# Filler transposes on TensorE in three places of a fused attention and mixture-of-experts kernel

## The chip, the cores and the metric

The kernel runs on one core of one Trainium2 chip. The metric is the time of one execution on the device in microseconds (us), taken as the median over runs. Below, PE is TensorE (PEld its weight loads), ACT ScalarE, DVE VectorE, POOL GpSimd and SP the engine that issues most DMAs. A program "block" gives each engine its own list of instructions; at the end of a block all engines meet.

## What is computed

16 sequences of 224 rows by 512 are normalised, attend to a context of 750 keys by 384 with 8 heads of 64, and are added to their input. A routed feed-forward with 8 experts follows: each token goes to its two best experts, and an expert takes at most 1120 tokens.

```
def _L0_xattn_ref(x, context, mask, W_q, W_k, W_v, W_o, b_o):
    q = (x @ W_q).reshape(b, n, HEADS, DIM_HEAD)
    k = (context @ W_k).reshape(b, j, HEADS, DIM_HEAD)
    v = (context @ W_v).reshape(b, j, HEADS, DIM_HEAD)
    sim = jnp.einsum('bihd,bjhd->bhij', q, k) * scale
    attn = jax.nn.softmax(jnp.where(mask[:, None, None, :], sim, max_neg), axis=-1)
    out = jnp.einsum('bhij,bjhd->bihd', attn, v).reshape(b, n, INNER)
    return out @ W_o + b_o

def _L0_ffn_ref(x, Wr, W1, W2):
    probs = jax.nn.softmax(xf.astype(jnp.float32) @ Wr, axis=-1)
    topk_probs, topk_experts = jax.lax.top_k(probs, TOP_K)
    for e in range(N_EXPERTS):
        vals, idx = jax.lax.top_k(g_masked, cap)
        h = jax.nn.relu(xf[idx] @ W1[e]) @ W2[e]
        y = y.at[idx].add(g[:, None] * h)
    return y.reshape(B, S, D)

x = x + _L0_xattn_ref(_layernorm(x), ctx_768, mask, ...)
x = x + _L0_ffn_ref(_layernorm(x), ...)
```

## The kernel before

Every operand of a product is kept as two fp32r parts, a high part (`_hi`, written by ACT) and the rest (`_lo`, written by DVE), and a product is three matmuls: hi by hi, lo by hi, hi by lo. So what PE makes goes to ACT, then to DVE, before PE may use it.

The program has five stages in order of time.

1. `preamble` starts the loads of the first rows (`x_sb`) and of the first context (`c_sb`), builds the 128x128 identity `ident`, and computes a flag that says whether the mask allows the short form of the attention. Every engine loads that flag and branches on it (line L1901). With these inputs the branch goes to `attention_short`.
2. The prologue of `attention_short` goes through `PRO_ORDER`: `fc0` to `fc2` transpose the context, 4 transposes each (L754), `fx0` to `fx3` the normalised rows, 4 each (L750), `k0` projects the keys of the first head pair in 9 matmuls of 384 columns and `q0` its queries in 12 of 448 (both L727). ACT and DVE split each result, and between them the weights that arrive (`w_hi` L533, `w_lo` L643); DVE also makes the statistics of the first rows (L601).
3. The attention runs over 8 pairs of sequences. The order of each engine's steps in a pair is a list written by hand (`PE_FIRST` for the first pair, `PE_STEPS`, `PE_END` behind the last). `s` is a step of scores (L799), `t` turns probabilities (L808), `o` multiplies by the values, `wo` is the output projection of one of four row tiles (12 matmuls of 512 columns, L727), `tt` turns that tile behind its second layer norm (4 transposes, L778), `lg` makes the router's logits (L782) and `lt` turns them (L836). DVE adds the residual (L630), makes the statistics and applies the norm (`xn`, L638); POOL computes 1/sqrt between the two.
4. `router`: DVE selects the two experts of each token and counts. PE counts over partitions (L1288) and computes positions (L1184, L1185).
5. `experts`: DVE builds one-hot tables (L1578) from which PE makes the first list of rows (`early_product`, L1772, 8 groups of 4 matmuls); the rows are gathered by DMA and turned (L1734), and then 24 blocks of expert products run (`hidden` and `output`, L1720) till the end, with PE nearly always busy.

PE's instructions wait only on semaphores of what they read and of the PSUM bank that they write. The banks of `proj` steps are `psJ0` and `psJ1` in turn: each step waits until the one two places before it is read. `psS1` is the second bank of scores, `psY0` the first bank of the experts' results.

Of the kernel before, what the change touches and what calls it, by code (L numbers as in the profile page):

```python
# [16 lines left out]
F32 = mybir.dt.float32  # L17
# [39 lines left out]
def wait_unless_first(engine, sem, value):  # L57

    if not isinstance(value, int) or value > 0:
        engine.wait_ge(sem, value)  # L60


def held(engine, passed, sem, value):
# [106 lines left out]
def order(text):  # L170

    named = []
    for word in text.split():
        kind = word.rstrip("-0123456789")
        named.append((kind, int(word[len(kind):])))
    return named
# [43 lines left out]
""")  # L220


PE_END = order("""
    o-4 t-3 t-2 o-3 o-2 t-1 wo0 o-1 wo1 wo2 tt0 wo3 tt1 tt2 tt3 lg0 lt0
""")
ACT_END = order("""
    t-3 t-2 o-4 o-3 o-2 t-1 o-1
""")
# [33 lines left out]


PRO_ORDER = order("fc0 fc1 fc2 fx0 fx1 fx2 fx3 k0 q0")
SPLIT_AT = {("fx", 0): "wk", ("k", 0): "wq", ("q", 0): "wv"}


# [19 lines left out]
def attention_short(nc, T, A):  # L287

    with ExitStack() as ctx:
# [430 lines left out]
        def _(pe):  # L720
            ident = T["ident"]
# [63 lines left out]
            def iteration(p, prev, nxt):  # L785
                for kind, i in pe_steps(prev, nxt):
# [16 lines left out]
                    elif kind == "t":  # L803
                        pe.wait_ge(normed, NU * p + i + 1)
                        if not early:
                            pe.wait_ge(pt_lo, NU * p + i - 1)
                        for it in range(2):
                            mm = nc.tensor.transpose(psT[i % 2][:, it * R:(it + 1) * R], P[:, i // 2 % 4, it, keys_a(half(i))], ident[0:R, 0:R])  # L808
                        if h:
                            for it in range(2):  # L810
                                mm = nc.tensor.transpose(psT[i % 2][:, S + it * R:S + (it + 1) * R],
                                                         P[:, i // 2 % 4, it, KA:2 * KA], ident[0:R, 0:R])
                        mm.then_inc(t_mm, 1)
                    elif kind == "o":
                        pe.wait_ge(pt_lo, NU * p + i + 1)
                        if i == 0:
                            pe.wait_ge(proj_done, last_of(p, prev, nxt, ("v", 0)))
                        if i == 1:
                            pe.wait_ge(proj_done, last_of(p, prev, nxt, ("v", 1), ("v", 2)))
                        if i == 2:  # L820
                            pe.wait_ge(proj_done, last_of(p, prev, nxt, ("v", 3)))
                        if i % 2 == 0 and (prev or i >= 4):
                            pe.wait_ge(o_lo, NU // 2 * p + i // 2 - 1)
                        out = psO[(i // 2) % 2][:, 0:S]
                        mm = product(out, lambda k, c: va[k][:, b, hp, h * DH:h * DH + 128], lambda k, c: pT[k][:, i % 2, 0:S], 1,
                                     first=h == 0, last=False)
                        if h:
                            mm = product(out, lambda k, c: vb[k][:, hp, b, :, :], lambda k, c: pT[k][:, i % 2, S:2 * S], 1, first=False)
                            mm.then_inc(o_mm, 1)
                    elif kind in RINGED:  # L830
                        proj(p, prev, nxt, kind, i, p + 2)
                    elif kind == "lt":
                        out = bank(p, prev, nxt, "lg", 0)
                        held(pe, passed, lg_copied, p)
                        for t in range(TP):
                            mm = nc.tensor.transpose(out[0:R, TP * R + t * E:TP * R + (t + 1) * E], lgT[:, t * R:(t + 1) * R], ident[0:E, 0:E])  # L836
                        mm.then_inc(lg_t, 1)

            for kind, i in PRO_ORDER:
                if kind == "q":  # L840
                    pe.wait_ge(zeros, 6)
                proj(None, False, True, kind, i, 1)
            iteration(0, False, True)
            pe.wait_ge(T["b_in"], 32)
            with pe.Fori(1, NPAIR - 1) as p:
# [342 lines left out]
def router(nc, T, A):  # L1188

    with ExitStack() as ctx:  # L1190
# [11 lines left out]
        steps_i, steps, signs = sb("steps_i", [R, LEVELS], I32), sb("steps", [R, LEVELS]), sb("signs", [R, NBLK, LEVELS])  # L1202
        over_step, signed = sb("over_step", [R, E, LEVELS]), sb("signed", [R, NBLK, E, LEVELS])
        extra = sb("extra", [R, NBLK, E])
        ps = ctx.enter_context(nc.psum_tensor("count_ps", [128, 512], F32))
        iotas, consts, step, counted, counts = sem("iotas"), sem("consts"), sem("step"), sem("counted"), sem("counts")
        marks, placed, tables = sem("marks"), sem("placed"), sem("tables")
        block = ctx.enter_context(nc.Block())
# [1 line left out]
        @block.sync  # L1210
        def _(sp):
            for pair in range(EARLY):
                load_pair(sp, T, A, 0, pair)
            sp.wait_ge(T["dump_cleared"], 16 * CAPT)
# [68 lines left out]

        @block.tensor
        def _(pe):
            pe.wait_ge(consts, 5)
            pe.wait_ge(counts, 1)
            nc.tensor.matmul(ps[0:R, 0:E], T["ones_m"][:], cnt[:], start=True, stop=True).then_inc(counted, 1)  # L1288
            positions(pe, nc, T, marks, placed)
            pe.wait_ge(placed, 1)  # L1290
# [123 lines left out]
def experts(nc, T, A):  # L1414

    with ExitStack() as ctx:  # L1416
# [299 lines left out]
        def _(pe):  # L1716
# [94 lines left out]
            def more(n):  # L1811
                return nc.values_load(T["more"][0:1, n:n + 1], engines=(mybir.EngineType.PE,), min_val=0,
                                      max_val=1, skip_runtime_bounds_check_because="it is a comparison's result")

            for q in range(GROUPS):
                early_product(q)
            for c in range(DCH):
# [115 lines left out]
```

## Time and profile before

| | us |
|---|---|
| median of 3 runs (lowest, highest) | 2024.39 (2023.88, 2026.37) |
| the profiled execution | 2027.68 |
| its span, first to last instruction | 2026.0 |
| PE busy in the span | 1940.2 (96%) |
| prologue, up to the first scores | 35.5 |
| end of the logits | 541.5 |
| first expert product | 579.9 |

Reading it: times in rows are us from the start of the span. A page of the profile cuts the span into 40 slices. The granted clock is the share of 2.4 GHz that PE got: 1.00 or 0.50. Matmuls are pipelined, so the time that one takes from the next is the distance between their starts; the duration in a row is longer, and of a group of n it is n-1 distances and one duration.

### The profile page before, as it was taken

How to read it: one execution, taken by the hardware profiler on the slowest of the kernel's cores; microseconds unless marked ns; L12 is line 12 of the kernel's file. 1: busy time of each engine (PE TensorE's matmuls, PEld its weight loads, DVE VectorE, ACT ScalarE, POOL GpSimd, SP SyncE). 2: the span in 40 equal slices, each digit the busy share in tenths (PEclk: the TensorE clock that was granted, in tenths of full speed). 3: DMA queues.
4: the chain of work that ended last, by engine and by line, in shares of the span. 5: the costliest groups of instructions: out<-in, count | busy, mean ns of one | idle time of the engine just before them, and what ended most of it. 6: DMA issues, size and time to landing. Idle time of an engine off the chain costs nothing.

```text
span 2026.0 us, 30188 instructions
## 1 busy us (share of the span) xinstructions
PE 1940.2 (96%) x11419; PEld 1722.4 (85%) x11419; DVE 1000.5 (49%) x2471; ACT 715.7 (35%) x1928; POOL 476.6 (24%) x560
## 2 busy tenths in 40 slices
PE   5999999999679999999999999999999999999997
PEld 4888888888468889998898889888988888889896
DVE  5888888887574362243224323522343353236221
ACT  4866667766222151122112211421232142124111
POOL 2555455555311111011101110211101020111101
PEclk9999999999769999999999999999999999999999
DMA  7131223311233162034103400521242143115102
GB/s 213 36 89 55 70 53 89 89 55 54 79 135 93 23 190 47 1 101 129 30 2 94 136 21 13 157 72 32 51 134 62 15 135 94 32 28 160 31 7 26
DMA packets 96316, 148.40 MB, mean 73 GB/s; under 512 B 8608, under 2 KB 50096, under 8 KB 96160
## 3 DMA queue, kind: packets, MB, share of 16 engines
q1 hardware_dynamic: 80288, 109.41, 17.1%
q0 software_dynamic: 15872, 36.71, 10.1%
q8 instruction: 123, 2.02, 0.4%
q14 instruction: 33, 0.27, 0.0%
HBM read 110.70 MB, written 35.39 MB: 72 GB/s over the span
## 4 chain that ended last, share of the span: by engine, by line
PE 70%; DVE 1%; issue 1%; POOL 0%; POOLq 0%; ACT 0%; DVEq 0%
PE psH L1720 34%; PE psY L1720 32%; PE psY L1759 2%; PE psX L1734 2%; PE psI L1782 1%; DVE w_lo L1135 0%; PE psI L1772 0%; POOL out_dram L1504 0%; DVE hT_lo L1694 0%; POOLq L1416 0%; ACT hT_hi L1534 0%; PE psI L1788 0%; DVE moves L1570 0%; DVE onehot L1578 0%; DVE slot_tile L1655 0%
## 5 line engine op out<-in xcount | busy, mean ns | idle before, releaser
L1694 DVE SCALAR_TENSOR_TENSOR hT_lo<-psH,hT_hi 128x384 fp32r<-128x384 f32 (+1 forms) x384 | 209.7, 546 | 869.1 <-ACT hT_hi L1534 529.3
L1534 ACT ACTIVATE hT_hi<-psH 128x384 fp32r<-128x384 f32 (+1 forms) x384 | 185.2, 482 | 1065.1 <-PE psH L1720 1065.1
L1720 PE MATMUL psH<-xgT_hi,w_hi 128*128 128x256 f32 (+3 forms) x1536 | 477.2, 311 | 9.0 <-issue 8.2
L1720 PE MATMUL psH<-xgT_lo,w_hi 128*128 128x256 f32 (+3 forms) x1536 | 475.1, 309 | 3.7 <-issue 3.7
L1720 PE MATMUL psH<-xgT_hi,w_lo 128*128 128x256 f32 (+3 forms) x1536 | 476.2, 310 | 2.1 <-issue 2.1
L1720 PE MATMUL psY<-w_hi,hT_hi 128*128 128x512 f32 (+1 forms) x921 | 371.7, 404 | 1.5 <-DVE hT_lo L1694 1.5
L1720 PE MATMUL psY<-w_lo,hT_hi 128*128 128x512 f32 (+1 forms) x921 | 362.5, 394 | 0.0
L1720 PE MATMUL psY<-w_hi,hT_lo 128*128 128x512 f32 (+1 forms) x921 | 362.3, 393 | 0.0
L1720 PEld LDWEIGHTS psH<-xgT_hi,w_hi 128*128 128x128 f32 x1536 | 291.0, 189 | 37.1 <-issue 20.1
L1720 PEld LDWEIGHTS psH<-xgT_lo,w_hi 128*128 128x128 f32 x1536 | 291.3, 190 | 16.4 <-issue 1.5
L1720 PEld LDWEIGHTS psH<-xgT_hi,w_lo 128*128 128x128 f32 x1536 | 291.0, 189 | 2.6 <-issue 2.6
L1493 POOL DMA_INDIRECT xg<-xn_rows,gid x72 | 71.3, 991 | 856.8 <-PE psX L1734 457.7
L1720 PEld LDWEIGHTS psY<-w_hi,hT_lo 128*128 128x128 f32 (+1 forms) x921 | 171.4, 186 | 41.1
L1504 POOL DMA_INDIRECT out_dram<-ys,sid x72 | 113.4, 1575 | 394.7 <-DVE ys L1626 380.1
L1720 PEld LDWEIGHTS psY<-w_lo,hT_hi 128*128 128x128 f32 (+1 forms) x921 | 172.5, 187 | 27.2 <-issue 1.6
L1720 PEld LDWEIGHTS psY<-w_hi,hT_hi 128*128 128x128 f32 (+1 forms) x921 | 172.2, 187 | 24.4 <-DVE hT_lo L1694 0.2
L1135 DVE TENSOR_TENSOR w_lo<-stage,w_hi 128x512 fp32r<-128x512 f32 x256 | 164.8, 686 | 2.0 <-ACT w_hi L1130 1.9
L1130 ACT ACTIVATE w_hi<-stage 128x512 fp32r<-128x512 f32 x256 | 146.5, 625 | 27.8 <-DMA stage<-in_L_ffn_W_dram 27.7
L475 POOL TENSOR_TENSOR rsum<-ssum,minus_one 112x2 f32<-112x2 f32 x128 | 92.7, 724 | 151.4 <-ACT probs L543 151.1
L543 ACT ACTIVATE probs<-probs,nmax 112x192 f32<-112x192 f32 x256 | 113.4, 447 | 11.5 <-DVE nmax L654 11.3
L477 POOL TENSOR_TENSOR probs<-probs,rsum 112x384 f32<-112x384 f32 x128 | 107.1, 837 | 10.0
L654 DVE CUSTOM_DVE_ANT_0 probs<-psS,mask_bias 112x192 f32<-112x192 f32 x256 | 79.5, 350 | 6.1 <-PE psS L799 4.0
(229 smaller groups left out, 2854.1 us busy)
## 6 DMA issues: line engine op xcount, KB each, us to landing
stage<-in_L_ffn_W_dram SPq DMA_DIRECT2D x128, 512.0 KB, 4.6
x_sb<-in_x_dram SPq DMA_DIRECT2D x8, 896.0 KB, 5.6
x_res<-in_x_dram SPq DMA_DIRECT2D x8, 896.0 KB, 5.5
out_dram<-x_res SPq DMA_DIRECT2D x8, 896.0 KB, 4.8
xn_rows<-xn SPq DMA_DIRECT2D x8, 896.0 KB, 4.8
c_sb<-in_ctx_dram SPq DMA_DIRECT2D x8, 384.0 KB, 6.1
c_sb<-in_ctx_dram SPq DMA_DIRECT2D x32, 96.0 KB, 5.7
out_dram<-zrow SPq DMA_DIRECT2D x9, 256.0 KB, 4.4
```

The costliest lines, as they stand in the source:

```text
L475: nc.gpsimd.tensor_tensor(rsum[:, i % 4, :], ssum[:, i % 4, :], T["minus_one"][0:R, :], ALU.pow).then_inc(recip, 1)
L477: nc.gpsimd.tensor_tensor(probs(i), probs(i), rsum[:, i % 4, :].unsqueeze(2).to_broadcast([R, 2, NKEY]), ALU.mult).then_inc(normed, 1)
L543: e = nc.scalar.activation(probs(i)[:, it, :], probs(i)[:, it, :], ACT.Exp, bias=nmax[:, i % 4, it:it + 1], scale=-1.0, accum_out=ssum[:, ...
L654: s = nc.vector.tensor_tensor_reduce(out=probs(i)[:, it, :], in0=psS[i % 2][0:R, it * NKEY:(it + 1) * NKEY], in1=mb[:, b, mask_order(half( ...
L1130: nc.scalar.activation(piece(T, 0, pair, j), staged(T, pair, j), ACT.Copy).then_inc(T["w_hi_done"], 1)
L1135: engine.tensor_tensor(piece(T, 1, pair, j), staged(T, pair, j), f32(piece(T, 0, pair, j)), ALU.subtract).then_inc(T["w_lo_done"], 1)
L1493: nc.gpsimd.indirect_dma_start(out=xg[0:m, t, :], out_offset=None, in_=A["xn2"], in_offset=bass.IndirectOffsetOnAxis(ap=gid[e % 2][0:m, c: ...
L1504: nc.gpsimd.indirect_dma_start(out=A["out"], out_offset=bass.IndirectOffsetOnAxis(ap=sid[e % 2][0:m, c:c + 1].bitcast(U32), axis=0), in_=y ...
L1534: h = nc.scalar.activation(hT[0][:, f % 2, 0:m], psH[f % 2][:, 0:m], ACT.Relu)
L1694: h = nc.vector.scalar_tensor_tensor(out=hT[1][:, f % 2, 0:m], in0=psH[f % 2][:, 0:m], scalar=0.0, in1=f32(hT[0][:, f % 2, 0:m]), op0=ALU. ...
L1720: mm = nc.tensor.matmul(out, stationary(a, c), moving(b, c), start=first and c == chunks[0] and j == 0, stop=last and c == chunks[-1] and ...
L1734: mm = nc.tensor.transpose(psX[c % 2][:, at:at + m], xg[0:m, t, c * 128:(c + 1) * 128], T["ident"][0:m, 0:m])
```

## The change

A new function `turn_over` transposes the identity matrix into a PSUM bank that nobody reads at that time, so many times as it is told. Nothing waits for these transposes, and they wait for nothing. They are put in

- the prologue: 22 ahead of `fc0`, 4 ahead of `fc2`, 7 ahead of `fx0`, 4 ahead of `fx2`, 2 ahead of `k0`, 3 ahead of `q0`, and 16 behind `q0`, ahead of the first scores;
- the list `PE_END` behind the last pair: 6 ahead of `wo2`, 10 ahead of `tt1`, 4 ahead of `tt2`, 5 ahead of `lg0`;
- the router: 48 at the start of PE's part; and 16 at the start of PE's part of `experts`.

```
+def turn_over(nc, T, out, times):
+    for _ in range(times):
+        nc.tensor.transpose(out, T["ident"][:], T["ident"][:])
...
-PE_END = order("""
-    o-4 t-3 t-2 o-3 o-2 t-1 wo0 o-1 wo1 wo2 tt0 wo3 tt1 tt2 tt3 lg0 lt0
-""")
+PE_END = order("o-4 t-3 t-2 o-3 o-2 t-1 wo0 o-1 wo1 x6 wo2 tt0 wo3 x10 tt1 x4 tt2 tt3 x5 lg0 lt0")
...
 PRO_ORDER = order("fc0 fc1 fc2 fx0 fx1 fx2 fx3 k0 q0")
+IDLE = {("fc", 0): 22, ("fc", 2): 4, ("fx", 0): 7, ("fx", 2): 4, ("k", 0): 2, ("q", 0): 3}
...
+                    elif kind == "x":
+                        turn_over(nc, T, psS[1][:, 0:128], i)
...
             for kind, i in PRO_ORDER:
                 if kind == "q":
                     pe.wait_ge(zeros, 6)
+                turn_over(nc, T, psS[1][:, 0:128], IDLE.get((kind, i), 0))
                 proj(None, False, True, kind, i, 1)
+            turn_over(nc, T, psS[1][:, 0:128], 16)
             iteration(0, False, True)
...
+        ps, idle = [ctx.enter_context(nc.psum_tensor(n, [128, 512], F32)) for n in ("count_ps", "idle_ps")]
...
         def _(pe):
+            turn_over(nc, T, idle[:, 0:128], 48)
             pe.wait_ge(consts, 5)
             pe.wait_ge(counts, 1)
...
+            turn_over(nc, T, psY[0][:, 0:128], 16)
             for q in range(GROUPS):
                 early_product(q)
```

On PE, the start of the prologue before; `L719` is the branch that ends the jump into `attention_short`, `L754` are the context's transposes and `L750` those of the rows.

```order
L719 UNCONDITIONAL_BRANCH
L754 MATMUL psJ0<-ident,c_sb 128x128 x4
L754 MATMUL psJ1<-ident,c_sb 128x128 x4
L754 MATMUL psJ0<-ident,c_sb 128x128 x4
L750 MATMUL psJ1<-ident,x_sb 128x112 x4
L750 MATMUL psJ0<-ident,x_sb 128x112 x4
```

The same place on PE in the changed kernel, where `L66` is the line of `turn_over`:

```order
L724 UNCONDITIONAL_BRANCH
L66 MATMUL psS1<-ident 128x128 x22
L759 MATMUL psJ0<-ident,c_sb 128x128 x4
L759 MATMUL psJ1<-ident,c_sb 128x128 x4
L66 MATMUL psS1<-ident 128x128 x4
L759 MATMUL psJ0<-ident,c_sb 128x128 x4
L66 MATMUL psS1<-ident 128x128 x7
L755 MATMUL psJ1<-ident,x_sb 128x112 x4
```

The 22 transposes stand behind the jump, between it and the first context transpose; nothing else changed its place.

On PE, the end of the last pair's tail and the router before (`L778` turns the row tiles, `L782` the logits, `L1288` the count, `L1184` and `L1185` the positions):

```order
L778 MATMUL psJ0<-ident,xn2 128x112 x4
L778 MATMUL psJ1<-ident,xn2 128x112 x4
L778 MATMUL psJ0<-ident,xn2 128x112 x4
L782 MATMUL psJ1<-x2T,wr 8x448 x4
L836 MATMUL psJ1<-ident,lgT 112x8 x4
...
L1288 MATMUL count_ps<-cnt,ones_m 112x8
L1184 MATMUL psI<-xg,after 112x256
L1185 MATMUL psI<-xg,ones_m 112x256
```

The same place in the changed kernel:

```order
L66 MATMUL psS1<-ident 128x128 x10
L783 MATMUL psJ0<-ident,xn2 128x112 x4
L66 MATMUL psS1<-ident 128x128 x4
L783 MATMUL psJ1<-ident,xn2 128x112 x4
L783 MATMUL psJ0<-ident,xn2 128x112 x4
L66 MATMUL psS1<-ident 128x128 x5
L787 MATMUL psJ1<-x2T,wr 8x448 x4
L843 MATMUL psJ1<-ident,lgT 112x8 x4
...
L66 MATMUL idle_ps<-ident 128x128 x48
L1298 MATMUL count_ps<-cnt,ones_m 112x8
```

The fillers stand between steps whose order among themselves is the old one; no other engine's list changed.

## Rows read from the trace of the kernel before

**Rows 1.** The page: the granted clock in 40 slices, in tenths.
```profile
PEclk9999999999769999999999999999999999999999
```

**Rows 2.** One line's instructions: count, duration ns min/median/max, first and last start.
```profile
L1901 PEldq COMPARE_BRANCH  x1: 5177/5177/5177, 6.1 to 6.1; - x1
...
L754 PE MATMUL psJ<-ident,c_sb x12: 421/421/477, 11.3 to 15.8; 128*128 128x128 f32 x12
```

**Rows 3.** Timeline, PE, prologue: start, us, line, tile, shape, count [idle before <-releaser].
```profile
11.29 1.97 PE L754 MATMUL psJ<-ident,c_sb 128*128 128x128 f32 x8 [7.45 <-issue]
...
20.84 1.75 PE L750 MATMUL psJ<-ident,x_sb 112*128 112x112 f32 x8 [1.11 <-DVE xT_lo L596]
...
27.09 0.71 PE L727 MATMUL psJ<-xT_hi,w_hi 128*128 128x448 f32 x1 [0.70 <-DVE w_lo L643]
...
35.48 0.50 PE L799 MATMUL psS<-k,q_hi 128*112 128x192 f32 x1 [3.63 <-DVE q_lo L596]
```

**Rows 4.** Timeline, ACT and DVE, prologue.
```profile
12.45 0.60 ACT L512 ACTIVATE cT_hi<-psJ 128x512 fp32r<-128x512 f32 x1 [5.08 <-PE psJ L754]
...
14.40 1.25 DVE L596 TENSOR_TENSOR cT_lo<-psJ,cT_hi 128x512 fp32r<-128x512 f32 x2
...
22.46 1.37 DVE L596 TENSOR_TENSOR xT_lo<-psJ,xT_hi 128x448 fp32r<-128x448 f32 x2 [1.14 <-ACT xT_hi L510]
```

**Rows 5.** Busy time by stretch: us, PE, PEld, DVE, ACT, POOL (instructions), clock, DMA.
```profile
27.00:31.65 4.65, 4.56 (x12) 3.80 (x12) 3.08 (x6) 2.13 (x5) 0.00 (x0) 1.00 1.09 258
...
35.10:38.40 3.30, 2.92 (x14) 2.92 (x15) 0.97 (x5) 0.00 (x0) 0.00 (x0) 0.50 1.08 325
...
69.20:72.60 3.40, 2.34 (x19) 1.97 (x19) 3.35 (x11) 3.01 (x11) 1.77 (x3) 1.00 0.00 0
...
516.40:519.70 3.30, 3.30 (x15) 2.93 (x14) 1.02 (x2) 0.90 (x2) 3.30 (x4) 0.50 0.03 5
...
536.90:540.20 3.30, 3.30 (x5) 0.53 (x4) 0.00 (x0) 0.00 (x0) 0.00 (x0) 0.50 0.64 223
...
543.70:550.70 7.00, 0.00 (x0) 0.03 (x1) 6.59 (x15) 2.19 (x4) 2.08 (x24) 0.50 0.87 300
...
1752.00:1755.30 3.30, 3.30 (x11) 2.74 (x10) 1.09 (x3) 0.61 (x2) 1.75 (x2) 0.50 1.02 142
```

**Rows 6.** Timeline, PE, at a granted clock of 1.00.
```profile
40.73 0.39 PE L727 MATMUL psJ<-xT_hi,w_hi 128*128 128x448 f32 x1
...
42.99 0.37 PE L727 MATMUL psJ<-xT_hi,w_lo 128*128 128x448 f32 x1
...
70.39 0.66 PE L754 MATMUL psJ<-ident,c_sb 128*128 128x128 f32 x4 [0.25 <-DVE k L596]
...
504.50 2.42 PE L782 MATMUL psJ<-x2T,wr 128*8 128x448 f32 x6
...
531.71 0.55 PE L778 MATMUL psJ<-ident,xn 112*128 112x112 f32 x4
```

**Rows 7.** Timeline, DVE and PE, the last pair's tail.
```profile
533.57 1.12 DVE L684 COPY x2T<-psJ 128x448 f32<-128x448 f32 x2
...
534.61 0.53 DVE L638 TENSOR_SCALAR xn<-x_res,mv,rs 112x512 f32<-112x512 f32 x1
...
536.67 4.86 PE L782 MATMUL psJ<-x2T,wr 128*8 128x448 f32 x8 [0.81 <-DVE x2T L684]
```

**Rows 8.** Timeline, PE and DVE, router and start of the experts.
```profile
550.70 0.51 PE L1288 MATMUL count_ps<-cnt,ones_m 112*112 112x8 f32 x2 [8.02 <-DVE cnt L1252]
552.00 1.19 PE L1184 MATMUL psI<-xg,after 112*112 112x256 f32 x2 [0.78 <-DVE xg L1177]
552.98 1.06 PE L1185 MATMUL psI<-xg,ones_m 112*112 112x256 f32 x2
...
559.88 7.27 PE L1772 MATMUL psI<-early_ids,onehot 112*128 112x10 f32 x32 [5.84 <-DVE onehot L1578]
...
560.93 0.69 DVE L1578 TENSOR_TENSOR onehot<-iota,slot_row 112x512 fp32r<-112x512 f32 x1 [0.51 <-PE psI L1772]
```

More of the change, by code:

```diff
@@ L60, in wait_unless_first, with turn_over @@
         engine.wait_ge(sem, value)
+def turn_over(nc, T, out, times):
+    for _ in range(times):
+        nc.tensor.transpose(out, T["ident"][:], T["ident"][:])
 def held(engine, passed, sem, value):
@@ L220 @@
 """)
-PE_END = order("""
-    o-4 t-3 t-2 o-3 o-2 t-1 wo0 o-1 wo1 wo2 tt0 wo3 tt1 tt2 tt3 lg0 lt0
-""")
+PE_END = order("o-4 t-3 t-2 o-3 o-2 t-1 wo0 o-1 wo1 x6 wo2 tt0 wo3 x10 tt1 x4 tt2 tt3 x5 lg0 lt0")
 ACT_END = order("""
@@ L264 @@
 PRO_ORDER = order("fc0 fc1 fc2 fx0 fx1 fx2 fx3 k0 q0")
+IDLE = {("fc", 0): 22, ("fc", 2): 4, ("fx", 0): 7, ("fx", 2): 4, ("k", 0): 2, ("q", 0): 3}
 SPLIT_AT = {("fx", 0): "wk", ("k", 0): "wq", ("q", 0): "wv"}
@@ L831, in iteration @@
                         proj(p, prev, nxt, kind, i, p + 2)
+                    elif kind == "x":
+                        turn_over(nc, T, psS[1][:, 0:128], i)
                     elif kind == "lt":
@@ L841, in _ @@
                     pe.wait_ge(zeros, 6)
+                turn_over(nc, T, psS[1][:, 0:128], IDLE.get((kind, i), 0))
                 proj(None, False, True, kind, i, 1)
+            turn_over(nc, T, psS[1][:, 0:128], 16)
             iteration(0, False, True)
@@ L1204, in router @@
         extra = sb("extra", [R, NBLK, E])
-        ps = ctx.enter_context(nc.psum_tensor("count_ps", [128, 512], F32))
+        ps, idle = [ctx.enter_context(nc.psum_tensor(n, [128, 512], F32)) for n in ("count_ps", "idle_ps")]
         iotas, consts, step, counted, counts = sem("iotas"), sem("consts"), sem("step"), sem("counted"), sem("counts")
@@ L1285, in _ @@
         def _(pe):
+            turn_over(nc, T, idle[:, 0:128], 48)
             pe.wait_ge(consts, 5)
@@ L1813, in more @@
                                       max_val=1, skip_runtime_bounds_check_because="it is a comparison's result")
+            turn_over(nc, T, psY[0][:, 0:128], 16)
             for q in range(GROUPS):
```

## The prediction, made before the changed kernel ran

> **What bounds the kernel now.** I read the page first. PE is busy for 96% of the span, and its granted clock is full in all slices but three [rows 1]; behind the router it is the expert products that set the time, and the change touches none of them. What it can move is the time ahead of them: the prologue, where PE waits for splits by ACT and DVE, the last pair's tail, and the router. Second came the busy time by stretch with the granted clock. It stands at 0.50 (1.2 GHz) from 35.1 to 38.4 while PE works all the time, again at 516.4, at 536.9 and at 1752.0, for 3.3 us each, and from 543.7 up to 588, the whole of the router, where PE does nothing for 7 us [rows 5]. Each of these falls stands behind a stretch in which PE waited, and each rise behind one in which it worked without a pause.
>
> The clock column reads 1.00 ahead of 35, but the distances between starts do not. The 12 matmuls of q0, from 27.09 on [rows 3], are 4.56 us of work, 0.38 each [rows 5]; 12 of the same shape that start from 40.73 to 42.99 are 2.26 / 11 = 0.205 apart [rows 6]. So q0 ran at half clock, and so did all ahead of it. That is the third view: the timeline of PE, ACT and DVE from 0 to 45, with the wait ahead of each row. It holds the point on which I decide. PE's wait of 7.45 us ahead of fc0 [rows 3] is not free time for PE's list: its branch into the block takes 5.18 us, from 6.06 to 11.24 [rows 2], and PE can run nothing of the block until it is over. The page calls the wait "issue", and fc0 starts 0.05 us behind the branch.
>
> **The unit.** At half clock 8 transposes take 1.97 us of which the last one's own 0.42 [rows 3, 2]: 1.55 / 7 = 0.22 us each. At full clock four take 0.66 or 0.55 with the last one's whole length in it [rows 6]; I take half of 0.22, 0.11.
>
> **Prologue, the 22 ahead of fc0.** They stand behind the branch, so fc0 moves by 22 x 0.22 = 4.8 us at half clock, or 4.2 if the clock rises behind the first 16 or so (16 x 0.22 + 6 x 0.11). What hides it: ACT's split of fc0 is there at 12.45 + 0.60 = 13.05, and DVE comes to it at 14.40 [rows 4], so 1.35 us are covered. DVE's list is in order: the rows' norm, the weights' splits and x's splits stand behind cT_lo, so DVE moves by 2.4 (with the rise, fc0's own four being 0.4 shorter) to 3.5 us (without), and up to q0 all goes by DVE.
>
> **Prologue, what a full clock gives back.** DVE waits 1.14 us for the second two row transposes [rows 4], which take PE 1.75 us [rows 3]; at full clock about half of the wait goes, 0.55. k0 is not on the path: q0 waits for DVE's weights. q0 itself: 12 x (0.38 - 0.205) = 2.1 us; I take 2.0, since the level may not hold through k0's wait. From the first scores at 35.48 on [rows 3] PE works 2.92 of 3.30 us at half clock [rows 5]; at full that is half, 1.6 given back, and the first pair starts so much earlier. Sum of the prologue: +2.4 - 0.55 - 2.0 - 1.6 = -1.75 us.
>
> **The other fillers there** fit the waits in which they stand. The tightest is 3 ahead of q0, 3 x 0.22 = 0.66 in a wait of 0.70; 4 ahead of fx2 are 0.88 in 1.11; the 16 ahead of the scores 3.5 in 3.63 [rows 3]. I cost them at nothing; the cover is DVE's work, which also moves later by the 22. Were a fifth of it gone, they would cost some 0.5 us together.
>
> **Tail.** Six ahead of wo2 stand where PE has no wait: 6 x 0.11 = +0.66, in full, as wo3 waits for wo2's residual. Ten ahead of tt1 and four ahead of tt2 are 1.5 us; DVE first copies tt1 and tt2 at 533.57, 1.9 us behind the last of wo3, and then applies the norm at 534.61 [rows 7, 6], so I put 0.2 on the path. Five ahead of the logits are 0.55 in a wait of 0.81 [rows 7]: nothing. In return the logits run at full clock: they took 4.86 us, most at 0.50 [rows 7, 5]; six of the same at full clock take 2.42 [rows 6], so eight about 3.2: -1.65. Sum -0.8.
>
> **Router and first list.** PE's wait up to the count is 8.02 us [rows 8], some 7.4 of it in the router's block. The 48 take 48 x 0.11 = 5.3 us at full clock, 10.6 at half, and 34 at half would fit. Coming from logits at full clock I take the first, nothing added. The positions took 552.00 to 554.04 at half [rows 8]; at full 1.0 less, on the path, since DVE waits for them; but PE would be idle again for the last 2 us ahead of the count, so -0.6. The 16 of the experts' block take at most 3.5 us of a wait of 5.84 [rows 8]: nothing. The first list, 7.27 us for 32 matmuls, waits on PE: DVE needs 0.69 for each of 8 tables [rows 8], so a full clock could give 7.27 - 8 x 0.72 = 1.5 at most; I take half, -0.7, because a 10-column matmul leaves most of PE idle. The bounds are 0 and -1.5. From the gather on (7 us without PE work and without fillers) all is as before.
>
> **The sum** against the profiled execution: -1.75 - 0.8 - 0.6 - 0.7 = -3.85, 2027.7 to 2023.8. That execution is 3.3 us above the median of 2024.39. Two of its half-clock stretches, at 516.4 and 1752.0 [rows 5], each cost half of 3.3 us, which is that difference: where the clock falls is not the same in every run. So a median run has less to win back, in q0 and in the logits above all, while the costs (2.4 and 0.86) stay. I carry some six tenths of the gain: -2.4, which is **2022.0 us**, and 2019.5 to 2026 for this case alone. It is 0.12%, within what a measurement of this kernel can tell from no change, about 0.2%, or 4 us.
>
> **Do transposes lift the clock?** In the stretch from 69.2 to 72.6 PE was busy 2.34 of 3.40 us, the four context transposes at 70.39 among it, and the clock stayed at 1.00 [rows 5, 6]; the stretch behind it was at 1.00 too. So they seem to hold the level; no row shows a rise from transposes alone, since the rises at 38.4, 519.7, 540.2 and 1755.3 all stand behind matmuls. The Trainium skill ("TensorE: Matmul & The Clock Gate", Part 4: PE-mode transpose) says that the full clock does not engage for transpose mode, because it does not count as PE-busy the same way. By it the fillers are pure cost, the first rival below; the trace speaks against it for holding and is silent for rising.
>
> **Rivals.**
>
> *The fillers do not lift or hold the clock (slower).* Place: the 22 and the router's 48. DVE moves by 3.5 us in the prologue and nothing comes back; the 48 take 10.6 us for 7.4, +3.2; the tail +0.86. Sum +7.6: 2032.0. It decides when the granted clock is still 0.50 behind the 22 and behind the 48. For it: no rise from transposes in the trace. Against: the stretch at 69.2. Chance 0.15.
>
> *They hold a level but do not raise one.* The 22 cost 3.5; q0 runs at half as before; the 16 ahead of the scores hold the level to which q0 brought it, -1.6; tail -0.8; router about 0. Sum about +1: 2025.5. Chance 0.18, no change that can be measured.
>
> *The branch of 5.18 us is long only in this execution, or only under the profiler.* Then PE is in its block at 6.1, the loads of the context set fc0, and the 22 are covered; the 2.4 us of cost fall away and the clock is up before fc0, so the transposes and splits gain another 0.5. Against 2022.0 that is 2019.0. For it: the other engines pass the same branch in under 0.1 us; against: DVE too starts its first row only at 11.5, though it is ready earlier, and transfers fill the DMA queues all that time. Chance 0.17, faster.
>
> *The forecast*: 0.50, with a tail below 2020.3 of 0.06 and above 2028.4 of 0.02.
>
> **How the numbers follow.** Faster by over 0.2% (below 2020.3): 0.16 of the third rival and 0.06: 0.22. Slower by over 0.2% (above 2028.4): 0.14 of the first rival and 0.02: 0.16. The rest, 0.62, is within 0.2%. The range runs from 2018.0, where the third rival and the full sum with all bounds lie, to 2028.5, which leaves out the first rival's 0.15 and little else.
>
> **What the changed kernel's profile would show.** Right: the branch still ends near 11.2; fc0 starts at 15.4 to 16.0; DVE's first cT_lo is 2.4 us later or more; the starts of q0 are 0.205 apart; the first scores start at 34 to 35.5, hardly earlier than 35.48; the clock is 1.00 through the logits and the positions take 1.0 us. Wrong: fc0 at 11.3 to 12 (third rival); q0's starts 0.38 apart and the clock at 0.50 behind 48 fillers, with the count later than DVE's cnt (first rival); or PE waits in the expert products that have moved by more than 2 us.

## The result

The changed kernel takes 2016.65 us, median of 6 runs (2016.13 to 2018.78), beside 2025.02 us for the kernel before in 6 runs of the same session (2023.88 to 2028.0). The ratio is 0.9957, with a 95% interval of 0.9947 to 0.9967: faster by 0.43%, 8.4 us. In the experiments below, too, the ratio is the one on record; it is not the quotient of the two medians beside it and differs from that by up to 0.1%, 2 us. The forecast was 2022.0 us with a range of 2018.0 to 2028.5, so the time lies outside the range, on the fast side. The experiments put the greater part of that down to something the prediction did not look at. The transposes, where they stand in TensorE's list, make all the code behind them move, and that alone is worth some 9 us here. What they do by running is worth 3.4 us (1.6 to 5.5) with the experts' code at its old place, near the 2.4 us of the forecast, and at its new place 0 to 2 us, which the intervals can't tell from nothing.

### The profile after, up to the router

The page shows a span of 2015.5 us and a granted clock that is below 9 tenths in one slice, where [rows 1] has two (a 7 and a 6; the prediction's "all slices but three" is a misreading, on which no term of its sum rests):

```profile
PEclk9999999999979999999999999999999999999999
```

TensorE's branch into the attention block (line 1901 before, 1912 now), in the view of one line's instructions, as [rows 2]:

```profile
L1912 PEldq COMPARE_BRANCH  x1: 5980/5980/5980, 6.1 to 6.1; - x1
```

The prologue on PE, as in [rows 3] (start, us, line, tile, shape, count, idle before); L66 is the line that issues the fillers:

```profile
12.10 4.64 PE L66 MATMUL psS<-ident 128*128 128x128 f32 x22 [8.07 <-issue]
16.58 1.04 PE L759 MATMUL psJ<-ident,c_sb 128*128 128x128 f32 x8
...
29.43 0.44 PE L732 MATMUL psJ<-xT_hi,w_hi 128*128 128x448 f32 x1 [1.39 <-issue]
...
31.73 0.36 PE L732 MATMUL psJ<-xT_hi,w_lo 128*128 128x448 f32 x1
31.94 1.91 PE L66 MATMUL psS<-ident 128*128 128x128 f32 x16
35.73 0.34 PE L804 MATMUL psS<-k,q_hi 128*112 128x192 f32 x1 [1.89 <-DVE q_lo L601]
```

and DVE's first split of the context, which [rows 4] has at 14.40:

```profile
17.85 1.29 DVE L601 TENSOR_TENSOR cT_lo<-psJ,cT_hi 128x512 fp32r<-128x512 f32 x2 [3.78 <-ACT cT_hi L517]
```

The 22 start behind the branch, as forecast, and take 4.64 us, 0.21 us each: half clock. The eight transposes of fc0 right behind them take 1.04 us, against 1.97 in [rows 3]: full clock. The 12 matmuls of q0 start 0.205 us apart (29.43 to 31.73), at full clock too. But the first scores start at 35.73, against 35.48 before: what the clock gave back, the 22 had taken.

Busy time by stretch, as [rows 5]: us, PE, PEld, DVE, ACT, POOL (instructions), granted clock, DMA.

```profile
36.90:40.10 3.20, 3.20 (x13) 3.20 (x13) 1.15 (x6) 0.76 (x2) 0.00 (x0) 0.50 1.06 335
516.00:519.50 3.50, 2.81 (x19) 2.38 (x19) 1.82 (x4) 1.26 (x3) 3.42 (x4) 1.00 0.00 0
...
552.30:559.00 6.70, 4.08 (x18) 3.68 (x19) 4.87 (x22) 0.77 (x2) 0.00 (x0) 0.50 0.01 4
559.10:562.30 3.20, 2.68 (x20) 2.34 (x20) 2.72 (x6) 0.00 (x0) 0.00 (x0) 1.00 0.00 0
562.50:586.20 23.70, 12.36 (x49) 10.99 (x49) 18.23 (x40) 4.10 (x9) 5.98 (x6) 0.50 0.45 153
...
1752.00:1755.30 3.30, 3.30 (x23) 3.03 (x23) 0.99 (x4) 0.60 (x2) 0.00 (x0) 1.00 0.00 0
```

The stretch at half clock behind the first scores is still there, 1.8 us later. Those at 516.4, 536.9 and 1752.0 of [rows 5] are gone, and the one from 543.7 to 588 has shrunk to 552.3 to 559 and 562.5 to 586.

The tail and the router on PE, as [rows 7] and [rows 8]:

```profile
524.63 0.82 PE L66 MATMUL psS<-ident 128*128 128x128 f32 x6
...
537.01 3.17 PE L787 MATMUL psJ<-x2T,wr 128*8 128x448 f32 x8 [0.26 <-DVE x2T L689]
...
541.90 5.43 PE L66 MATMUL idle_ps<-ident 128*128 128x128 f32 x48 [0.58 <-PEq L294]
549.41 0.33 PE L1298 MATMUL count_ps<-cnt,ones_m 112*112 112x8 f32 x2 [2.08 <-DVE cnt L1261]
550.71 0.69 PE L1193 MATMUL psI<-xg,after 112*112 112x256 f32 x2 [0.96 <-DVE xg L1186]
551.23 0.59 PE L1194 MATMUL psI<-xg,ones_m 112*112 112x256 f32 x2
...
558.60 1.24 PE L1782 MATMUL psI<-early_ids,onehot 112*128 112x10 f32 x8 [0.33 <-DVE onehot L1588]
```

The logits take 3.17 us for 4.86, the 48 fillers 5.43 us at full clock and inside the wait, and the positions are done 1.11 us behind their start where they took 2.04.

### The profile after, in the expert products

Lining up the same matmuls of the two traces gives where the time went. At the end of the attention (522 us) the changed kernel is 0.5 us ahead. At 626 us it is 1.9 us ahead, at 697 us 4.6, at 1056 us 5.2, at 1350 us 7.8, at 1567 us 9.8, at 1995 us 10.5. More than eight of the 10.5 us arise behind 626 us, where both kernels do the same work with the same instructions.

The view of the waits says what TensorE had less of. PE, 586 us to the end; engine, tile, line, what ended the wait: us in total, times, longest. The kernel before:

```profile
PE psH L1720 <- issue: 11.8, 17, 2.5
PE psY L1720 <- DVE hT_lo L1694: 1.5, 1, 1.5
PE psH L1720 <- DVE w_lo L1135: 0.8, 1, 0.8
PE psI L1782 <- DVE onehot L1578: 0.3, 1, 0.3
```

The changed kernel:

```profile
PE psH L1730 <- issue: 7.0, 11, 1.4
PE psI L1792 <- DVE onehot L1588: 0.3, 1, 0.3
```

14.4 us of waits have become 7.3. Five waits of the kernel before are over 1 us long (9.0 us together), two of the changed kernel (2.7 us). Of the 8 us, 7.1 are such waits, and 1.7 are the 3.3 us at half clock at 1752.0 of [rows 5]; they stand right behind the longest but one of the waits, 2.09 us up to 1751.30.

### What these waits are

"Issue" says only that no engine and no transfer of data was waited for. One of them close up, in the kernel before: the branch in the experts' loop (line 1826), in the view of one line's instructions from 634 to 642 us,

```profile
L1826 PEldq COMPARE_BRANCH  x1: 3552/3552/3552, 634.2 to 634.2; - x1
```

then PE's timeline over the same time,

```profile
637.78 0.41 PE L1720 MATMUL psH<-xgT_hi,w_hi 128*128 128x320 f32 x1 [0.17 <-issue]
...
638.32 0.31 PE L1720 MATMUL psH<-xgT_hi,w_hi 128*128 128x320 f32 x1
641.13 0.30 PE L1720 MATMUL psH<-xgT_lo,w_hi 128*128 128x320 f32 x1 [2.50 <-issue]
```

and the DMA queues from 638.3 to 641.1 us (queue, kind: packets, MB, share):

```profile
q8 instruction: 1, 0.02, 2.9%
```

The branch lasts 3.55 us, from 634.2 to 637.7, covered to within 0.17 us by matmuls that were issued ahead of it. Four matmuls follow. Then nothing is issued for 2.5 us, and in that time one packet of 16384 bytes arrives on the queue whose kind is "instruction"; it ends at 639.7, and 1.43 us later PE goes on. TensorE's program comes in such pieces, 108 of them from 586 us to the end, in this kernel and in the changed one.

In the changed kernel the same branch and the same matmuls, in the same two views:

```profile
L1837 PEldq COMPARE_BRANCH  x1: 3371/3371/3371, 632.4 to 632.4; - x1
```

```profile
636.36 0.31 PE L1730 MATMUL psH<-xgT_hi,w_hi 128*128 128x320 f32 x1
636.51 0.31 PE L1730 MATMUL psH<-xgT_lo,w_hi 128*128 128x320 f32 x1
```

The branch lasts 3.37 us, about as long, and the fifth matmul starts 0.15 us behind the fourth. The branch is not what differs. What differs, by the theory, is how much of the piece in which it lands is left before the next one is needed. In the trace a filler is two instructions, a weight load and a matmul. At 256 instructions in a piece, as the Trainium skill has it in the section named below, 128 fillers are one piece; e4 and e2 bear that period out. No trace shows an address, so where a branch lands in its piece is worked out from counts and not seen.

The packet stands ahead of the wait's end everywhere: in the 14 profiles of this study PE has 146 waits of more than 0.3 us behind 586 us, and every one ends between 1.17 and 1.63 us behind the end of an instruction packet. With one packet in some 13 us, chance would have put about one in thirty there. The Trainium skill ("Runtime: NRT & Kernel Launch", Instruction fetch mechanics) says the same of the mechanism: instructions come in blocks of 16 KiB, 256 instructions, that are fetched ahead in order, and a taken branch whose target is not among those present has to wait for a fetch. It calls the cost of passing from block to block mostly hidden. By these traces it is hidden except near a branch: all 146 waits begin within 3.2 us behind the end of one or while one lasts, and they are up to 2.7 us long.

### The profile page after: what moved, and what is told of

Its sections match the earlier page's. It is cut to its first block, busy times and chain, and to the rows that moved or that the text cites. A ratio compares the mean times of both kernels' runs of the same rounds, so it can differ in the third digit from the quotient of the medians.

```text
span 2015.5 us, 30481 instructions
## 1 busy us (share of the span) xinstructions
PE 1946.9 (97%) x11566; PEld 1731.6 (86%) x11566; DVE 1000.8 (50%) x2471; ACT 715.5 (36%) x1928; POOL 476.7 (24%) x560
## 4 chain that ended last, share of the span: by engine, by line
PE 70%; DVE 1%; issue 1%; POOL 0%; POOLq 0%; ACT 0%; DVEq 0%
PE psH L1730 34%; PE psY L1730 32%; PE psY L1769 2%; PE psX L1744 2%; PE psI L1792 1%; DVE w_lo L1144 0%; PE psI L1782 0%; POOL out_dram L1514 0%; DVE onehot L1588 0%; POOLq L1426 0%; PE psI L1798 0%; DVE moves L1580 0%; DVE slot_tile L1665 0%; DVE ys L1663 0%; DVE psH L1678 0%
```

## The experiments

Two theories. **Place:** the 147 transposes are also 294 instructions, which stand in TensorE's program ahead of the experts' code and move it; that move makes the gain behind 626 us, and it would come without running one of them. **Running:** the fillers, by the clock or by when the experts start, make the gain there too. To tell them apart, transposes are put where they are never executed: at the end of the general attention, which this input skips (e1 to e8), or in the block between router and experts, which it skips too (e9 to e12). These texts call the first the address theory. In them, waits behind 585 us are counted as 14.3 in the kernel before and 7.6 in the changed one, 0.1 or 0.3 from the views above.

**e1, moved by 147, nothing run.** The kernel before, with, at the end of TensorE's list in the general attention:

```diff
                     mm.then_inc(made, 1)
+            for _ in range(147):
+                nc.tensor.transpose(ps[0][:, 0:128], ident[:], ident[:])
```

> The kernel before, with 147 identity transposes (a load and a matmul each, 294 instructions) added to PE's list of attention_general, which these inputs never run: nothing more is executed, but all of PE's code behind that list lies 294 instructions further on. Theory (the address): PE stalls in the expert products, 14.3 us of waits of its own behind 585 us before and 7.6 us after the change, come from loading code of 16 KB pieces, and their length depends on where a branch lands in a piece; then this kernel shows the 7.6 us and gains most of what the changed kernel gained, -5 to -8 us against before. Rival (the clock): the changed kernel is faster because of its fillers at work; then this one is the same as before within 1.5 us, with 14 us of waits.

Measured: 2018.52 us beside 2027.47, ratio 0.9954 (0.9941 to 0.9967). That is 9.3 us, somewhat more than the 5 to 8 expected, and all of the changed kernel's gain, with no added instruction executed. The waits behind 586 us are 7.3 us, two of them over 1 us, as in the changed kernel.

**e2, all 147 run, the code moved on to a whole number of pieces.** The changed kernel with 109 that never run, so that the experts' code stands 256 fillers, two pieces, behind where it was:

```diff
+            for _ in range(109):
+                nc.tensor.transpose(ps[0][:, 0:128], ident[:], ident[:])
```

> The changed kernel with 109 more transposes in the list that is never run: with its 147 fillers PE's code of the experts is moved by 256 x 2 = 512 instructions, or 32 KB at 64 bytes each, two pieces of 16 KB exactly, so it lies in the pieces as before. Address: the waits behind 585 us are back at about 14 us and the time is 2021 to 2024, what the prediction's sum gave. Clock: 2016 to 2018, as the changed kernel.

Measured: 2024.92 us beside 2027.47, ratio 0.9983 (0.9973 to 0.9992), 0.9 us above the range expected. Most of the gain is gone though every filler runs. The waits of the kernel before are back, at the same branches (PE, 586 us to the end):

```profile
PE psH L1732 <- issue: 12.2, 16, 2.5
PE psY L1732 <- issue: 1.1, 1, 1.1
PE psH L1732 <- DVE w_lo L1146: 0.7, 1, 0.7
PE psI L1794 <- DVE onehot L1590: 0.3, 1, 0.3
```

This run is also the fillers' own worth, at the old place: 0.17%, 3.4 us, interval 1.6 to 5.5. In its profile the gain was 3.4 us at 597 us; part of that went again in a stretch at half clock that begins at 637.0, within the 2.5 us wait (635.45 to 637.99), and is twice as long as the one at 1752.0 of [rows 5], which e2 does not have (busy time by stretch):

```profile
636.95:643.75 6.80, 5.76 (x17) 4.99 (x18) 1.09 (x3) 0.60 (x2) 3.04 (x2) 0.51 0.86 108
```

**e4, moved by 128, nothing run.** As e1, with `range(128)`: one whole piece.

> The kernel before with 128 transposes (256 instructions, 16 KB, one piece) in the list that is never run. Address, if only the place within a piece of 16 KB counts: as before within 1.5 us, waits behind 585 us at about 14 us. If any move of the code helps: as the kernel with 147. Clock: as before.

Measured: 2026.65 us, ratio 0.9993 (0.9984 to 1.0001), waits 13.6 us, five over 1 us. A whole piece does nothing that the interval can tell. So it is not that code was added, nor how far it moved.

**e3, without the 22.** The changed kernel, the 22 taken out of the prologue and put where they never run:

```diff
-IDLE = {("fc", 0): 22, ("fc", 2): 4, ("fx", 0): 7, ("fx", 2): 4, ("k", 0): 2, ("q", 0): 3}
+IDLE = {("fc", 2): 4, ("fx", 0): 7, ("fx", 2): 4, ("k", 0): 2, ("q", 0): 3}
```

> The changed kernel without the 22 fillers ahead of fc0; 22 transposes stand in the list that is never run, so the experts' code lies as in the changed kernel. By the prediction's step the 22 delay DVE by 2.4 to 3.5 us and are not covered, since they stand behind PE's branch; their removal lets fc0 start at about 12 and gives the first scores at 32.5 to 34 and 2 to 3 us against the changed kernel, unless the clock then stays at half through q0, which takes 2.0 of it back (0 to 1 us in all). Rival (the 22 are what lifts the clock for the whole prologue): slower than the changed kernel by 1 us or more.

Measured: 2015.11 us, ratio 0.9934 (0.9921 to 0.9947), against 0.9957 and 0.9948 for the changed kernel in its two sessions. By these the 22 cost 0.14 to 0.23%, 2.8 to 4.7 us; but each ratio has an interval of 2.0 to 2.7 us on each side, and no session has both kernels, so the times alone show this weakly. The prologue's rows, further below, show it better.

**e5, the changed kernel once more,** in the session of the next three.

> The changed kernel once more, so that it stands beside the parts on one chip. It gained 8.4 us on the kernel before. Theory now: 8 to 9 us is what 147 transposes in the list that is never run gave too (9.0), so all 147 fillers at work add nothing or up to -2 here: 2016 to 2018.5 where the kernel before is at 2025 to 2027.5.

Measured: 2017.97 us beside 2028.18, ratio 0.9948 (0.9935 to 0.9962).

**e6, the prologue's 36 alone, e7, the 89 of tail, router and experts' start alone,** each with the rest of the 147 never run (111 and 58).

> Of the fillers only the 36 of the prologue behind the 22 (4, 7, 4, 2, 3 and 16); the other 111 stand in the list that is never run, so the experts' code lies as in the changed kernel. Against the kernel with all 147 never run (9.0 us under the kernel before): if the 36 help by lifting or holding the clock through q0 and the first scores, 1 to 3 us less, -10 to -12 in all; rival, that without the 22 the clock does not rise in time: the same, -9.

> Only the fillers of the tail (25), the router (48) and the experts' start (16); 58 stand in the list that is never run. The prediction's terms for them were -0.8, -0.6 and -0.7, and the profile of the changed kernel shows the router's first list done 2.3 us earlier: 1.5 to 3 us under the kernel with 147 never run, -10.5 to -12 in all. Rival: six ahead of wo2 and the rest eat it: -9.

Measured: e6 2015.32 us, 0.9945 (0.9932 to 0.9959); e7 2021.66 us, 0.9967 (0.9955 to 0.9979). e6 is 11.2 us below before, inside the 10 to 12 expected and 1.9 us ahead of e1, which the intervals do not separate. e7 was expected at -10.5 to -12 and is at -6.7, by its ratio 2.6 us slower than e1, which runs no filler at all; these intervals overlap too. Its prologue shows part of the reason (PE's timeline, 6 to 19 us):

```profile
11.79 0.47 PE L759 MATMUL psJ<-ident,c_sb 128*128 128x128 f32 x1 [7.94 <-issue]
16.05 1.65 PE L759 MATMUL psJ<-ident,c_sb 128*128 128x128 f32 x7 [3.78 <-issue]
```

One transpose, then 3.78 us of nothing, where [rows 3] has all eight together at 11.29. An instruction packet runs from 13.57 to 14.61; PE goes on 1.44 us behind its end. The 58 that never run stand ahead of the attention's code too, and had moved the landing place of the first branch, by the look of it to just ahead of the end of a piece. So the kernel compared two things at once; e10 puts that right.

**e8, moved by 64, nothing run.** As e1, with `range(64)`: half a piece.

> The kernel before with 64 transposes (128 instructions, half a piece of 16 KB) in the list that is never run. If the stalls depend on the place within a piece, this third place shows a third sum of waits behind 585 us, other than 14 us; which way is open. If 147 helped for another reason than its place in a piece (its size, its distance), half a piece gives nothing: 14 us and the time of before.

Measured: 2037.26 us beside 2028.18, ratio 1.0048 (1.0034 to 1.0062): slower by 0.48%, 9.7 us, by code that is never executed. PE's waits, 586 us to the end:

```profile
PE psH L1722 <- issue: 11.8, 12, 2.6
PE psY L1722 <- issue: 3.6, 3, 1.7
PE psY L1722 <- DVE hT_lo L1696: 1.7, 1, 1.7
PE psI L1784 <- DVE onehot L1580: 0.3, 1, 0.3
```

17.4 us, seven over 1 us (12.5 us together). Where 147 took away 9 us, 64 add as much.

**e9, the experts' code alone moved, by 19.** The kernel before, with 19 in the skipped block behind the router:

```diff
+            for _ in range(19):
+                nc.tensor.transpose(ps[:, 0:128], T["ident"][:], T["ident"][:])
             nc.tensor.matmul(ps[0:R, 0:E * NT], T["after"][:], flat(tie[:]), start=True, stop=False)
```

> The kernel before, with 19 transposes that never run, this time in the branch between the router and the experts that this input skips: TensorE's code of the attention stays where it was, that of the experts moves by 38 instructions, which is as far as 147 move it if only the place within a 16 KB piece counts (147 = 128 + 19). Address theory (place within a piece, in the expert products): the first 585 us as before, within 1 us apart from the usual scatter of the start; TensorE's own waits behind 585 us 7 to 10 us in place of 14.3; total 6 to 9 us below before, ratio 0.9956 to 0.9970. Rival, that the 147 helped by where they put the attention's code: nothing, ratio 0.999 to 1.001. Rival, that the number of pieces or the sheer distance counts and not the place within a piece: 19 give no more than a seventh of the 9 us, ratio above 0.999.

Measured: 2019.86 us beside 2030.59, ratio 0.9957 (0.9944 to 0.9970). 19 fillers' worth of code behind the attention does what 147 ahead of it did; both rivals named there fall. The waits:

```profile
PE psH L1722 <- issue: 8.0, 14, 1.7
PE psY L1722 <- issue: 0.3, 1, 0.3
PE psI L1784 <- DVE onehot L1580: 0.3, 1, 0.3
```

**e10, the late 89 with the attention where it was.** As e7, the 58 in the skipped block behind the router.

> The 25 of the tail, the 48 of the router and the 16 ahead of the experts, as in e7, but the 58 that never run now stand in the skipped branch behind the router: the attention's code begins where it does in the kernel before, the experts' stands where it does in the changed kernel. In e7 TensorE issued one transpose at 11.8 us and the next at 16.05, behind the arrival of a second instruction piece (13.6 to 14.6 us). Address theory: that stall goes, first scores 2.5 to 3.5 us earlier than in e7, total 2.5 to 3.5 us below e7's 2021.7 (2018.0 to 2019.2, ratio 0.9949 to 0.9957). Rival, that the fillers of tail and router cost 2 to 3 us: total stays at e7's, ratio 0.9965 to 0.997. The tail alone is to show +0.65 us before the second output product and -1.55 in the logits, as in the changed kernel.

Measured: 2020.95 us beside 2030.59, ratio 0.9954 (0.9941 to 0.9968). The ratio is inside the range given and 0.13% better than e7's, but the intervals overlap, and its own reaches into the rival's range. What the trace shows is firmer. PE's start:

```profile
11.42 1.97 PE L759 MATMUL psJ<-ident,c_sb 128*128 128x128 f32 x8 [7.44 <-issue]
14.73 1.12 PE L759 MATMUL psJ<-ident,c_sb 128*128 128x128 f32 x4 [1.34 <-DVE cT_lo L601]
```

The stall is gone. The first scores start at 34.65 against e7's 36.44, 1.8 us earlier where 2.5 to 3.5 were expected. By the 100th matmul only 0.5 us of it is left, since e10's clock is at half for 6.8 us there and e7's for 3.4. So the stall is not shown to be all of what e7 lost. Beside e9, with attention and experts at the same places and no filler run (0.9957), the 89 bring nothing that can be measured.

**e11, 55 fillers.** The changed kernel without the 22, without the six ahead of wo2, without the router's 48 and the 16 at the experts' start, 92 never run in the skipped block.

```diff
-PE_END = order("o-4 t-3 t-2 o-3 o-2 t-1 wo0 o-1 wo1 x6 wo2 tt0 wo3 x10 tt1 x4 tt2 tt3 x5 lg0 lt0")
+PE_END = order("o-4 t-3 t-2 o-3 o-2 t-1 wo0 o-1 wo1 wo2 tt0 wo3 x10 tt1 x4 tt2 tt3 x5 lg0 lt0")
```

> The changed kernel without what its terms said costs or gives nothing: without the 22 ahead of the first context transposes, without the six ahead of the second output product, without the 48 in the router and the 16 ahead of the experts; 92 that never run in the skipped branch keep the experts' code where the changed kernel has it. 36 fillers in the prologue, 19 in the tail. By the terms: the changed kernel less 2.4 (the 22), less 0.66 (the six), plus 0.8 (the router's, at most): 2.3 us below it, about 2014.5 to 2015.5 beside a changed kernel at 2017, ratio to before 0.9932 to 0.9940. If the router's fillers are worth more than 0.8 us, or the start's place matters, 2016 to 2018.

Measured: 2017.16 us beside 2030.59, ratio 0.9936 (0.9923 to 0.9949). That is the ratio that the terms gave, and beside e9, in the same session, it is what well-placed fillers are worth by running: 0.21%, 4.3 us by the ratios and 2.7 by the medians. Each of its five executions is faster than each of e9's. With e3 (0.9934) it is the fastest, some 0.1 to 0.2% ahead of the changed kernel; the intervals of the ratios overlap.

**e12, the experts' code moved by 96.**

> The kernel before with 96 that never run in the skipped branch: the experts' code moved by three quarters of a piece, the attention's not. Address theory: some time between those of the other places (64 gave +9, 19 gave -9), with TensorE's own waits behind 585 us accounting for the difference from before within 2.5 us; the attention as before. No sign is claimed ahead. Rival (the place does not set it): ratio 0.999 to 1.001 and waits of 14.3 us again.

Measured: 2022.65 us, ratio 0.9967 (0.9954 to 0.9980), waits 8.9 us, 5.5 less than before, against 6.7 us in the time. It has two waits over 1 us, one of them the longest of all:

```profile
1387.49 0.41 PE L1722 MATMUL psH<-xgT_hi,w_hi 128*128 128x320 f32 x1 [2.70 <-issue]
```

Put by place, with the waits from the waits view and those over 1 us from the timeline:

| experts' code moved by, within a piece | kernels (fillers run) | ratio | PE waits behind 586 us | over 1 us |
|---|---|---|---|---|
| 0 | before (0) | 1 | 14.4 | 5, 9.0 us |
| 0 | e4 (0) | 0.9993 | 13.6 | 5, 8.9 us |
| 0 | e2 (147) | 0.9983 | 14.3 | 5, 8.5 us |
| 19 | e1 (0) | 0.9954 | 7.3 | 2, 3.2 us |
| 19 | e9 (0) | 0.9957 | 8.6 | 3, 4.3 us |
| 19 | changed (147) | 0.9957, 0.9948 | 7.3, 9.4 | 2, 2.7 us; 2, 3.1 us |
| 19 | e3 (125) | 0.9934 | 9.7 | 3, 4.3 us |
| 19 | e6 (36) | 0.9945 | 7.0 | 2, 2.7 us |
| 19 | e7 (89), e10 (89) | 0.9967, 0.9954 | 8.9, 9.2 | 2, 3.4 us; 3, 4.7 us |
| 19 | e11 (55) | 0.9936 | 8.7 | 3, 4.1 us |
| 64 | e8 (0) | 1.0048 | 17.4 | 7, 12.5 us |
| 96 | e12 (0) | 0.9967 | 8.9 | 2, 4.1 us |

The place sets the waits and not what runs: 13.6 to 14.4 us at 0, 7.0 to 9.7 at 19, 17.4 at 64. So it does with where they stand. Of the five waits of over 1 us in each of the three kernels at place 0, four stand at the same four branches and begin 0.9 to 1.1, 1.8 to 2.0, 1.5 to 1.7 and 1.1 to 1.2 us behind the branch's end; all nine profiles at 19 have, of these four, none, and one of their own, 1.8 to 2.0 us behind the end of another branch. Even the number of pieces that arrive behind 586 us goes with the place: 108 in each of the twelve profiles at 0 and 19, 114 at 64, 103 at 96. The four ratios of kernels that run nothing and differ from before (0.9954, 0.9957, 1.0048, 0.9967) go with the waits in sign, and are larger than these: 9.3 us for 7.1, 8.7 for 5.8, 9.7 for 3.0, 6.7 for 5.5. In some profiles the clock makes part of the rest. Between 600 us and the last 12 us, where it falls in every profile, it falls once in the kernel before, e7 and e8 (3.4 us each) and in e2 (6.8 us), each time within or right behind a wait of 1.8 us or more, and in none of the others; such waits stand without a fall too, as e12's of 2.70. The rest of e8's 9.7 us is open: its profiled execution took 2033.1 us, 4 below its own median.

## Why the prediction was wrong, step by step

**The step that failed** is in its first paragraph, "behind the router it is the expert products that set the time, and the change touches none of them", and again behind the router: "From the gather on [...] all is as before". No instruction there is touched, but each is moved by 294 instructions. e1 shows that the move alone brings 0.46% with nothing run, and e2 that without it the kernel comes to 0.9983, 2021 us on the scale of the forecast's 2024.39: within its range and within its own case. The waits that changed were in the trace of the kernel before, 14.4 us of them "issue" and the like behind 586 us, and nothing in the sum asked what sets them. The prediction did name the sign to look for, "PE waits in the expert products that have moved by more than 2 us": they moved by 7.

**The unit, 0.22 and 0.11 us:** right (4.64 us for 22; 5.43 for 48).

**The 22 stand behind the branch and delay fc0:** right, and of the rival the half in which the branch is long only in one execution is out. Whether it is long only under the profiler, the rival's other half, no run here tests: every trace is a profile. The branch takes 4.9 to 6.0 us in the 14 profiles. It was 0.8 us longer in the changed kernel's than in [rows 2], so fc0 began at 16.58, not by 16.0, and DVE's first cT_lo moved by 3.45 us, to the upper end of 2.4 to 3.5.

**What the full clock gives back in the prologue:** q0 as forecast. The 1.6 us of the first scores' stretch were not given back: the clock fell there all the same, at 36.8 for 35.1, and the first scores came just behind the 34 to 35.5 forecast. The prologue's sum, -1.75 us by the forecast, is +0.46 us against the kernel before at the 100th matmul, and -0.51 and +0.03 in the changed kernel's other executions (e5, e2). Without the 22 it is -2.5, -2.6 and -3.2 us (e3, e6, e11). Executions with no filler in the prologue and no stall there scatter from -2.0 to +0.8 (e1, e4, e8, e9, e10, e12), which is the size of the term itself. So by these six profiles the 22 cost some 2.8 us net where the forecast's own terms made them near nothing (+2.4 for the path, -2.1 and more through q0 given back). Most of what they were credited with, the other 36 bring without them: in e3 the clock rises at 17.2 us and is at half again only from 20.6 to 24.0 and from 34.3 on for 3.4 us.

**Do transposes lift the clock?** They do. Nothing but the 22 runs ahead of fc0, and fc0's eight take 1.04 us for 1.97. The 48 in the router stand at 1.00 throughout. The first two rivals fall. The Trainium skill ("TensorE: Matmul & The Clock Gate", Part 4: PE-mode transpose) has it that full clock does not engage for transpose mode; for these fp32 transposes of 128x128 the trace shows the opposite, and the measurement decides. Whether they were compiled into that mode the trace does not say.

**Tail:** right. In the changed kernel, e3, e7 and e10 the six ahead of wo2 cost 0.64 to 0.66 us, and the logits bring back 1.55: -0.9 us, for -0.8.

**Router and first list:** too good. The 48 fit, as forecast, and the positions were 0.9 us shorter. But "on the path, since DVE waits for them" was wrong, and the -0.6 was nothing: the gain was 1.37 us behind the logits and 1.28 at the first list's start (558.60 for 559.88). In the kernel before, the positions are done at 554.04, and DVE is in its own work until 554.52, its last before the next block (DVE's timeline):

```profile
554.36 0.16 DVE L1276 CAST ids<-id_i 112x32 f32<-112x32 int32 x1
555.98 0.42 DVE L1663 SCALAR_TENSOR_TENSOR slot_tile<-psI,xg 112x256 f32<-112x256 f32 x1 [1.45 <-PEq L1190]
```

The first list gained 1.0 us in the changed kernel's profile (about half of it ran in the 3.2 us at full clock from 559.1), 1.1 in that of e5, and nothing in those of e2, e3, e7 and e10. So -0.7 lies between two outcomes and is the middle of neither. e10 beside e9 says that all 89 together can't be told from nothing.

**The sum without the expert products** was -3.85 us, carried as -2.4. The changed kernel's profile has -1.84 us at 597 us, and e2's time has -3.4 (1.6 to 5.5). Size and sign were right, by terms that were partly wrong and cancelled.

**The range** left no room for a mechanism outside the sum. What was missing is a rival "the added code moves what stands behind it", of either sign; the runs show 9 us on both sides.

Open: why the two parts do not quite add. Place alone gives 0.9954 and 0.9957, running alone 0.9983; both together would be about 0.994, and the changed kernel has 0.9957 and 0.9948. The intervals allow it, and nothing here shows a cause.

## What to carry to other kernels

A change that adds instructions to an engine with a long straight program and branches in it moves the code behind them, and this alone can be worth as much as the edit; here +0.48 to -0.46% for the same work. Before a small gain or loss is put down to what an edit does, run its control: the same number of instructions where they are never executed. And where the page shows waits "issue" of 1 to 3 us shortly behind branches, the place of the code is something to tune, by adding or taking away up to one piece of it.

In this kernel fillers that lift the clock paid in waits that end on another engine, just ahead of work of TensorE (e11, 0.21%). Ahead of work that waits for them they cost their time: in the profiles, the 22 took back what the other 36 of the prologue had brought.

## What the runs showed of the hardware that was not expected

- A branch of TensorE in the experts' loop takes 0.06 to 0.08 us or 3.2 to 5.3 us, nothing between; 24 of 33 are long in every profile, and the nine short ones are the same nine in each. In the kernel before and in the changed one, one line's instructions (min/median/max in ns):

```profile
L1826 PEldq COMPARE_BRANCH  x33: 63/3559/4446, 580.3 to 1966.3; - x33
```

```profile
L1837 PEldq COMPARE_BRANCH  x33: 75/3437/4814, 578.0 to 1955.4; - x33
```

- The long ones are mostly covered, since the matmuls issued ahead of them go on running: the wait that spans the branch's end is 0.1 to 0.9 us, mostly. Of the 46 waits of over 1 us, 28 begin 0.5 to 2.3 us behind the end of a long branch, as if the piece in which the branch landed were used up and the next not there; the other 18 (1.0 to 1.9 us, and the longest of all, e12's 2.70) begin 0.9 to 2.7 us before the end of one, when the matmuls issued ahead of it have run out.
- From the end of an instruction packet to the matmul that ends the wait there are 1.17 to 1.63 us, in 146 of 146 waits of more than 0.3 us.
- Never-executed code cost 9.7 us in one place and saved 9.3 us in another.
- Transposes of the identity alone raise the granted clock, from 1.2 to 2.4 GHz behind 22 of them that ran without a pause.
